# Load order, weight splitting, degree computation and hidden-state layout changed in a two-layer graph network kernel

## What was changed

The second tile of x is loaded ahead of the graph, whose matrix has a semaphore of its own. Two weights are split in iterations 2 and 3, the other five one per iteration from 6 to 10. Degrees, their scaling and a transposition move from iterations 1 to 4 to the last iterations. The bias row of the first convolution is made within iteration 0 and copied in iteration 1. ScalarE runs a sigmoid on one column at the start. The second convolution's products are written to PSUM with a stride of four elements, in time-major order, so that `h_hi` and `h_lo` are written without a transposition; the hidden buffer moves to another slice.

```diff
+W_EARLY, W_LATE = (0, 6), (1, 2, 3, 4, 5)
+W_ORDER = W_EARLY + W_LATE
+W_AT = (2, 3, 6, 7, 8, 9, 10)
-        cell1, tanh1, hid1 = gates[:, 1, F_, :], gates[:, 0, F_, :], c[:, 3, :]
+        cell1, tanh1, hid1 = gates[:, 1, F_, :], gates[:, 0, F_, :], c[:, W_EARLY[-1], :]
+        def by_batch(a):
+            return a.rearrange("p (t b) -> p b t", b=TB)
+        def flat_tile(h, t):
+            return h[:, ds(t, 1), :, :].rearrange("p a t b -> p (a t b)")
...
-                if k == 0:
+                if k == 1:
                     sp.dma_start(graph_sb[:], graph).then_inc(graph_loaded, 16)
-                    sp.dma_start(gcn_b_sb[:], gcn_b.partition_broadcast(P)).then_inc(graph_loaded, 16)
+                    sp.dma_start(gcn_b_sb[:], gcn_b.partition_broadcast(P)).then_inc(gcn_b_loaded, 16)
... GpSimd
-                if isinstance(i, int) and i == 2:
+                if isinstance(i, int) and i == NT - 1:
                     pool.wait_ge(deg_ready, 1)
                     nc.gpsimd.tensor_tensor(dinv[:], deg3[:, 3:4], mhalf[:, 0:1], ALU.pow)
...
-                    nc.gpsimd.tensor_tensor(tile_by_batch(h_lo, t),
-                                            hid1.rearrange("p (b t) -> p b t", b=TB),
-                                            tile_by_batch(h_hi, t).bitcast(f32),
+                    nc.gpsimd.tensor_tensor(flat_tile(h_lo, t), hid1, flat_tile(h_hi, t).bitcast(f32),
                                             ALU.subtract).then_inc(hid_lo_ready, 1)
-                if isinstance(i, int) and 2 <= i <= 5:
-                    for m in range(2 * i - 4, min(2 * i - 2, 7)):
-                        weights_lo(m)
+                if isinstance(i, int) and i in W_AT:
+                    weights_lo(W_AT.index(i))
... ScalarE
+            act.wait_ge(mhalf_ready, 1)
+            nc.scalar.activation(first_sigmoid[:], mhalf[:, 0:1], ACT.Sigmoid)
-                    nc.scalar.activation(tile_by_batch(h_hi, t), hid1.rearrange("p (b t) -> p b t", b=TB),
-                                         ACT.Copy).then_inc(hid_hi_ready, 1)
+                    nc.scalar.activation(flat_tile(h_hi, t), hid1, ACT.Copy).then_inc(hid_hi_ready, 1)
... VectorE
-            dve.wait_ge(row_bias_done, 1)          # before iteration 0; now in iteration 1, ahead of h1
-            nc.vector.tensor_copy(row_bias[:], ps[:, 7, 0:P])
-            nc.vector.tensor_scalar(neg_row_bias, ps[:, 7, 0:P], -1.0, None, ALU.mult)
-                if isinstance(i, int) and 1 <= i <= 4:
-                    if i == 1:
-                        degrees()
-                    elif i == 2:
-                        scale_graph(0)
-                    elif i == 4:
-                        scale_graph(1)
+                if isinstance(i, int) and i == NT - 2:
+                    degrees()
+                elif isinstance(i, int) and i == NT - 1:
+                    scale_graph(0)
+                elif isinstance(i, int) and i == NT + 1:
+                    scale_graph(1)
... TensorE
-                    m = nc.tensor.matmul(ps[:, bank, b * P:(b + 1) * P], data[:, b, :], moving, start=True, stop=True)
+                    out_at = by_batch(ps[:, bank, :])[:, b, :] if by_time else ps[:, bank, b * P:(b + 1) * P]
+                    m = nc.tensor.matmul(out_at, data[:, b, :], moving, start=True, stop=True)
-                    data_times(3, u2, adjT_mov, conv2_done)
+                    data_times(3, u2, adjT_mov, conv2_done, by_time=True)
-                if isinstance(i, int) and i == 3:
+                if isinstance(i, int) and i == NT:
                     nc.tensor.transpose(ps[:, 7, 0:P], norm[:, 0, :], ident[:]).then_inc(scaledT_done, 1)
```

More of the change, by code:

```diff
@@ L178, in gnn_kernel @@
         mhalf = sb("mhalf", [P, TB])
+        first_sigmoid = sb("first_sigmoid", [P, 1])
         deg3 = sb("deg3", [P, 4])
@@ L197, in gnn_kernel @@
         graph_loaded = sem("graph_loaded")
+        gcn_b_loaded = sem("gcn_b_loaded")
         x_dma = [sem(f"x_dma{k}") for k in range(7)]
@@ L282, in skewed_loop @@
         def skewed_loop(engine, body, n_stages, lead=0):
-            for i in range(n_stages):
-                body(i, 0, i)
-            with engine.Fori(n_stages, NT) as i:
+            peeled = max(n_stages, lead)
+            for i in range(peeled):
+                body(i, 0, min(i, n_stages - 1))
+            with engine.Fori(peeled, NT) as i:
                 body(i, 0, n_stages - 1)
@@ L379, in layernorm_rstd, with weights_lo @@
                 nc.gpsimd.tensor_tensor(shift[:], neg_mean[:], rstd[:], ALU.mult).then_inc(ln_ready, 1)
-            def weights_lo(m):
-                pool.wait_ge(w_hi_ready, m + 1)
+            def weights_lo(k):
+                m = W_ORDER[k]
+                pool.wait_ge(w_hi_ready, k + 1)
                 nc.gpsimd.tensor_tensor(w_lo[:, m, :], w_raw[:, m, :], w_hi[:, m, :].bitcast(f32),
@@ L403, in convolutions @@
                     pool.wait_ge(hid_hi_ready, t + 1)
-                    nc.gpsimd.tensor_tensor(tile_by_batch(h_lo, t),
-                                            hid1.rearrange("p (b t) -> p b t", b=TB),
-                                            tile_by_batch(h_hi, t).bitcast(f32),
+                    nc.gpsimd.tensor_tensor(flat_tile(h_lo, t), hid1, flat_tile(h_hi, t).bitcast(f32),
                                             ALU.subtract).then_inc(hid_lo_ready, 1)
-                if isinstance(i, int) and 2 <= i <= 5:
-                    for m in range(2 * i - 4, min(2 * i - 2, 7)):
-                        weights_lo(m)
-            for i in range(6):
-                convolutions(i, 0, i)
-            with pool.Fori(6, NT - 1) as i:
+                if isinstance(i, int) and i in W_AT:
+                    weights_lo(W_AT.index(i))
+            for i in range(W_AT[-1] + 1):
+                convolutions(i, 0, min(i, 5))
+            with pool.Fori(W_AT[-1] + 1, NT - 1) as i:
                 convolutions(i, 0, 5)
@@ L470, in _, with weights_hi @@
         def _(act):
-            def weights_hi(m):
-                if m == 0:
+            act.wait_ge(mhalf_ready, 1)
+            nc.scalar.activation(first_sigmoid[:], mhalf[:, 0:1], ACT.Sigmoid)
+            def weights_hi(k):
+                m = W_ORDER[k]
+                if k == 0:
                     act.wait_ge(lstm_loaded, 32)
@@ L543, in convolutions @@
                     act.wait_ge(hid_ready, t + 1)
-                    nc.scalar.activation(tile_by_batch(h_hi, t), hid1.rearrange("p (b t) -> p b t", b=TB),
-                                         ACT.Copy).then_inc(hid_hi_ready, 1)
[L546 to L549, removed]
+                    nc.scalar.activation(flat_tile(h_hi, t), hid1, ACT.Copy).then_inc(hid_hi_ready, 1)
+                if isinstance(i, int) and i in W_AT:
+                    weights_hi(W_AT.index(i))
+            skewed_loop(act, convolutions, 6, W_AT[-1] + 1)
             def slot(job, prev, run):
@@ L645, in _ @@
             hand_over(1)
-            dve.wait_ge(row_bias_done, 1)
-            nc.vector.tensor_copy(row_bias[:], ps[:, 7, 0:P])
-            nc.vector.tensor_scalar(neg_row_bias, ps[:, 7, 0:P], -1.0, None, ALU.mult).then_inc(row_bias_ready, 1)
-            dve.wait_ge(row_bias_ready, 1)
             dve.wait_ge(x_ready, 3)
             def degrees():
-                dve.wait_ge(graph_loaded, 32)
+                dve.wait_ge(graph_loaded, 16)
                 dve.wait_ge(ident_ready, 2)
@@ L684, in convolutions @@
                 if isinstance(i, int) and i == 5:
-                    dve.wait_ge(w_ready, 4)
+                    dve.wait_ge(w_ready, len(W_EARLY))
                 if isinstance(i, int) and i == 3:
@@ L724, in convolutions @@
                     t = i - 1
+                    if isinstance(i, int) and i == 1:
+                        dve.wait_ge(row_bias_done, 1)
+                        nc.vector.tensor_copy(row_bias[:], ps[:, 7, 0:P])
+                        nc.vector.tensor_scalar(neg_row_bias, ps[:, 7, 0:P], -1.0, None, ALU.mult
+                                                ).then_inc(row_bias_ready, 1)
+                        dve.wait_ge(row_bias_ready, 1)
                     dve.wait_ge(conv1_done, t + 1)
@@ L877, in _, with data_times @@
             adjT_mov = adj_sb[:, 1, :]
-            pe.wait_ge(graph_loaded, 32)
-            nc.tensor.matmul(ps[:, 7, 0:P], gcn_b_sb[:, 0, :], adjT_mov, start=True, stop=True).then_inc(row_bias_done, 1)
-            def data_times(bank, data, moving, done):
+            pe.wait_ge(graph_loaded, 16)
+            def data_times(bank, data, moving, done, by_time=False):
                 for b in range(TB):
-                    m = nc.tensor.matmul(ps[:, bank, b * P:(b + 1) * P], data[:, b, :], moving, start=True, stop=True)
+                    out_at = by_batch(ps[:, bank, :])[:, b, :] if by_time else ps[:, bank, b * P:(b + 1) * P]
+                    m = nc.tensor.matmul(out_at, data[:, b, :], moving, start=True, stop=True)
```

(7 more changed lines are left out.)

## The program it belongs to

```python
h = relu(layernorm(x))
h = relu(adj @ (h @ Wg0 + bg0))          # graph convolutions, per batch entry
h = relu(adj @ (h @ Wg1 + bg1))
for p in 1..4:                            # LSTM over windows of p time steps
    h[:, last step of each window] = lstm_last(Wih[p], Whh[p], windows(h, p))
x = x + h
h = relu(layernorm(x))
A = adj + I; deg = rowsum(A) + colsum(A) - diag(A)
h = (A * deg^-1/2 * deg^-1/2) @ h         # second layer
x = x + batchnorm(relu(batchnorm(h @ W1.T + b1)) @ W2.T + b2)
```

## The kernel as it stood

| | |
|---|---|
| median of three | 479.18 us (477.60 to 479.36) |
| profiled execution | 477.62 us, span of its trace 475.8 us |
| TensorE / VectorE / ScalarE / GpSimd busy in the span | 412.5 / 366.2 / 327.3 / 252.7 us |
| mean granted TensorE clock | 0.972 |
| first stage (convolutions, LSTM of window 1) | about 0 to 128 us of the span |
| TensorE / VectorE busy in the 17 us from 31 to 48 us | 15.77 / 15.03 us |
| TensorE / VectorE busy in the 20 us from 86 to 106 us | 19.64 / 13.76 us |
| TensorE / VectorE busy in the 22 us from 106 to 128 us | 18.59 / 7.85 us |
| an untransposed 128x512 operation: ScalarE eviction to `rec_hi` / GpSimd product | 0.59 / 1.28 us |

### Its profile

One profiled execution on the slowest core, in us unless ns is written; L12 is line 12 of the kernel. 1 busy time (PEld: TensorE's weight loads), 2 busy tenths in 40 slices (PEclk: granted clock), 3 DMA queues, 4 the chain that ended last, 5 costly groups with the idle time before them and its releaser, 6 DMA issues.

```text
span 475.8 us, 8808 instructions
## 1 busy us (share of the span) xinstructions
PE 412.5 (87%) x2317; PEld 333.4 (70%) x2317; DVE 366.2 (77%) x868; ACT 327.3 (69%) x627; POOL 252.7 (53%) x250
## 2 busy tenths in 40 slices
PE   1779999998899999889999989996688988869975
PEld 1567777786678877789998889996665655423344
DVE  4989999944376867777776677678889999966766
ACT  1358888888877665766676776774367777769734
POOL 2448666656575645546654456557676768510000
PEclk9999999999999999999999999999699999989988
DMA  7700000000000000000000000000000000000008
GB/s 264 300 1 0 1 0 0 0 1 1 1 0 0 0 3 0 0 1 0 1 1 0 0 2 1 1 2 0 1 1 1 1 0 1 0 0 1 0 30 323
DMA packets 3626, 11.20 MB, mean 24 GB/s; under 512 B 785, under 2 KB 1169, under 8 KB 3217
## 3 DMA queue, kind: packets, MB, share of 16 engines
q1 hardware_dynamic: 3600, 10.90, 6.1%
HBM read 6.71 MB, written 4.19 MB: 23 GB/s over the span
## 4 chain that ended last, share of the span: by engine, by line
DVE 32%; PE 24%; issue 20%; ACT 9%; POOL 9%; DVEq 2%; DMA 1%; POOLq 1%; ACTq 0%; SPq 0%
PE ps L892 6%; PE ps L894 6%; PE ps L893 6%; DVE c L774 5%; DVE gates L749 4%; POOL gates L436 3%; DVE gates L770 3%; DVE st L607 3%; PE ps L886 3%; ACT gates L486 3%; ACT gates L501 2%; DVE c L633 2%; DVE half L613 2%; DVE X L814 2%; POOL h_lo L404 2%
## 5 line engine op out<-in xcount | busy, mean ns | idle before, releaser
L486 ACT ACTIVATE gates<-ps,lstm_bias 128x256 f32<-128x256 f32 (+2 forms) x312 | 159.9, 560 | 22.6 <-PE ps L894 17.2
L892 PE MATMUL ps<-h_hi,w_hi 128*128 (+3 forms) x264 | 87.5, 331 | 10.4 <-ACT gates L486 10.4
L892 PE MATMUL ps<-rec_hi,w_hi 128*128 (+3 forms) x240 | 80.7, 336 | 7.7 <-DVE rec_lo L705 7.6
L893 PE MATMUL ps<-h_lo,w_hi 128*128 (+3 forms) x264 | 84.0, 318 | 0.0
L894 PE MATMUL ps<-h_hi,w_lo 128*128 (+3 forms) x264 | 83.9, 318 | 0.0
L749 DVE TENSOR_TENSOR gates<-gates 128x336 f32<-128x336 f32 (+2 forms) x72 | 45.5, 632 | 48.1 <-ACT gates L501 48.1
L894 PE MATMUL ps<-rec_hi,w_lo 128*128 (+3 forms) x240 | 79.2, 330 | 0.0
L893 PE MATMUL ps<-rec_lo,w_hi 128*128 (+3 forms) x240 | 79.1, 330 | 0.0
L501 ACT ACTIVATE gates<-c 128x336 f32 (+5 forms) x72 | 35.1, 487 | 59.2 <-DVE c L774 52.5
L429 POOL TENSOR_TENSOR rec_lo<-gates,rec_hi 128x256 f32 (+5 forms) x48 | 49.6, 1034 | 41.1 <-DVE rec_hi L753 41.1
L892 PEld LDWEIGHTS ps<-h_hi,w_hi 128*128 128x128 f32 x264 | 50.5, 191 | 18.8 <-issue 10.7
(11 more groups left out here) (97 smaller groups left out, 782.9 us busy)
## 6 DMA issues: line engine op xcount, KB each, us to landing
out<-X SPq DMA_DIRECT2D x6, 512.0 KB, 2.7
X<-x SPq DMA_DIRECT2D x2, 1024.0 KB, 13.5
c<-lstm_w SPq DMA_DIRECT2D x1, 1792.0 KB, 10.4
X<-x SPq DMA_DIRECT2D x3, 512.0 KB, 7.8
out<-X SPq DMA_DIRECT2D x4, 256.0 KB, 2.1
X<-x SPq DMA_DIRECT2D x2, 256.0 KB, 4.2
graph_sb<-graph SPq DMA_DIRECT2D x1, 256.0 KB, 2.9
lin_sb<-lin_w SPq DMA_DIRECT2D x2, 128.0 KB, 12.6
```

Source lines behind the costliest of these rows:

```text
L486: nc.scalar.activation(dst, ps[:, k_bank, 0:n], func, bias=bias).then_inc(done, 1)
L892: nc.tensor.matmul(out_at, w_hi[:, m, w], hi, start=start, stop=False)
L893: nc.tensor.matmul(out_at, w_hi[:, m, w], lo, start=False, stop=False)
```

## On the chip

The kernel needs nearly the same time, 0.27% more.

The kernel takes 479.21 us (median of 20, 477.64 to 480.68) against 477.63 us before on the same chip (median of 20): ratio 1.0027, 95% interval 1.0016 to 1.0039. No gain, and a loss of about 0.3%. The profiled execution took 478.68 us, with a span of 476.9 us and a mean granted clock of 0.972, as before.

What follows compares the result with a forecast made beforehand. VectorE was taken to bound the start and, with TensorE nearly full, the middle; the hidden state's round the end. 7 - 1.5 + 3.5 - 0.5 = 8.5 us gained gave 470.7 us, range 465.5 to 475.5.

Steps and rivals of the forecast that it cites:

- 7 us won at the start: Start, VectorE setting the pace: earlier tile load, degrees gone, fewer weights in iterations 2 to 5, table load gone; 7 us gained.
- 1.5 us lost to the weights in the middle: Middle: five weights return, one per tile, mostly beside VectorE's PSUM work; charged 0.3 us each, 1.5 us.
- 3.5 us won at the end: End, hidden state's round setting the pace: untransposed operations take 0.59 and 1.28 us, 0.8 us less per tile, 3.5 us.
- 0.5 us lost to the degrees there: End: the degrees moved there cost at most 0.5 us, VectorE being idle much of the time.
- the sentence on the middle: Middle, VectorE busy 37.54 of 38 us: shorter `h_hi` and `h_lo` take nothing off, so no gain was counted.
- The load order: Start: loading the second tile of x first gives back about 2 us of VectorE's 2.81 us wait.
- The other terms: Start: degrees gone 1.9 us; one weight fewer in iterations 2 and 3, about 1 us each; later weights and table load, 1 us.
- the wait with the longer idle time: End: VectorE's wait for the hidden state's round, 1.12 us on ScalarE and 1.56 us on GpSimd, taken to set the pace.
- The rival named: Second convolution: strided PSUM writes take twice 1.05 us per tile, about 16 us over 16 tiles, 487 us; chance of slower 0.04.
- two of the terms: The earlier tile load at the start, about 2 us, and the shorter hidden-state round at the end, 3.5 us.

## Looking back

### Why the prediction was wrong

The forecast was 470.7 us, from 7 us won at the start, 1.5 us lost to the weights in the middle, 3.5 us won at the end and 0.5 us lost to the degrees there. That is a gain of 8.5 us, taken off the 479.18 us of three executions; measured was a loss of 1.6, 479.21 us against 477.63 for the kernel before, each the median of twenty.

The step that failed is the sentence on the middle: that shorter `h_hi` and `h_lo` operations take nothing off where VectorE is the limit. They take nothing off, but they move. ScalarE's copy to `h_hi` went from 1.13 to 0.62 us, GpSimd's subtraction for `h_lo` therefore began earlier against VectorE's work: in one tile of the middle 0.12 us ahead of VectorE's `neg_mean`, where before it began 0.60 us behind it. `neg_mean` and `var_eps` are two instructions on four columns each, in a row in the layer norm. One of them, 0.16 us long before, then took 1.24 us in each of seven tiles, because it waited for GpSimd to end. VectorE was the engine that set the pace, so the tile's period, the time from the `h_lo` of one tile to that of the next, rose by the whole of it, from 6.11 to 7.21 us, 7.7 us in all from tile 1 to tile 8. This is the main cause of the missing gain, and it is shown: with one wait that lets GpSimd begin only after those two instructions, the changed kernel took 472.39 us, 0.9891 of the kernel before, at a period of 6.19 us. With the transposed layout put back alone it took 474.83 us; the layout alone, put into the kernel before, made that slower, 485.43 us.

The trace before held the warning. In the middle the normalisation took 2.06 us for four instructions that take 1.11 us alone, since GpSimd's gate product ran beside it, and `var_eps` ended only 0.4 us before the subtraction began. And at the start two instructions on four columns had already met this fate, beside the two weight subtractions of iteration 2 (timelines of VectorE and GpSimd before):

```profile
19.44 2.50 POOL L383 TENSOR_TENSOR w_lo<-c,w_hi 128x512 fp32r<-128x512 f32 x2
19.60 1.12 DVE L613 TENSOR_TENSOR half<-st 128x4 f32<-128x4 f32 x1
...
20.73 1.23 DVE L615 TENSOR_TENSOR half<-st 128x4 f32<-128x4 f32 x1
```

The Trainium skill, in "SBUF — State Buffer", section "SBUF: two separate sides", says that VectorE and GpSimd share a pair of SBUF ports under an exclusive lock: of a GpSimd instruction and a VectorE instruction that runs in a two-port mode or has two SBUF inputs (the latter only against a GpSimd instruction that reads SBUF), whichever starts first holds the pair for its whole instruction. By that rule an instruction of any length can pay up to the whole of GpSimd's, and the trace agrees: 0.16 became 1.24 us beside a subtraction of 1.33 us. `var_eps` has two SBUF inputs; `neg_mean` has one, and no trace shows in which mode it ran.

The start won 5.4 us by tile 1, not 7. The load order, counted at 2 us, brought 0.1: the wait for the second tile, 2.81 us, turned into one of 2.98 us for the third, whose statistics began at 10.89 instead of 11.01 us. The prediction took it that the next chunks come close behind; they did not. The other terms carry the gain. VectorE began the statistics of the fifth tile 1.36 us earlier than before (17.34 against 18.70 us), with the degrees gone; of the sixth 2.77 us and of the seventh 3.80 us earlier, with one weight subtraction instead of two in iterations 2 and 3; and ScalarE the first gates 5.08 us earlier (28.31 against 33.39 us), with the 1.28 us table load ahead of them gone.

The end won 0.8 us, not 3.5. The layout is worth little there: with the transposed layout put back the last seven tiles took 34.45 us (87.65 to 122.10) against 33.49 with the change. The hidden state's round did get shorter, but a second round of almost the same length ran beside it: gates on TensorE, the second convolution, ScalarE's `rec_hi`, VectorE's `rec_lo`, and gates again. The first gate product of a tile in the timelines of TensorE, before:

```profile
112.95 0.50 PE L892 MATMUL ps<-rec_hi,w_hi 128*128 128x512 f32 x1 [0.52 <-DVE rec_lo L705]
...
117.64 0.50 PE L892 MATMUL ps<-rec_hi,w_hi 128*128 128x512 f32 x1 [1.43 <-DVE rec_lo L705]
```

and after, with the eviction and the low part that release it:

```profile
115.91 0.50 PE L907 MATMUL ps<-rec_hi,w_hi 128*128 128x512 f32 x1 [0.52 <-DVE rec_lo L715]
...
119.18 0.60 ACT L554 ACTIVATE rec_hi<-ps 128x512 fp32r<-128x512 f32 x1
...
119.81 0.69 DVE L715 SCALAR_TENSOR_TENSOR rec_lo<-ps,rec_hi 128x512 fp32r<-128x512 f32 x1 [1.96 <-ACT rec_hi L554]
...
120.55 0.50 PE L907 MATMUL ps<-rec_hi,w_hi 128*128 128x512 f32 x1 [1.42 <-DVE rec_lo L715]
```

4.69 us before, 4.64 us after. That this second round sets the pace there is read from these waits; no run tested it. The prediction followed the wait with the longer idle time and did not ask which wait comes next.

The rest held or was small. The weights were charged at 1.5 us. From tile 1 to tile 8 the kernel before took 42.79 us; with five weights there and the transposed layout put back it took 44.15 us, 1.4 more, and with the new layout and the subtraction held back 43.31 us, 0.5 more. So the charge was right or somewhat high. They are not to blame for the period: split early again, with the rest of the change in place, they left it at 7.22 us, and the kernel took 483.07 us. The degrees cost nothing at the end: the tile in which they are made took 5.79 us (`h_lo` at 99.79 and 105.58 us), 5.78 us before. The rival named, that strided PSUM writes double the second convolution, did not come: its eight matrix passes for a tile took 1.05 us before and after.

What stays open: with the subtraction held back the last `h_lo` begins 6.4 us earlier than before (119.43 against 125.83), but the span ends only 4.9 us earlier. The 1.5 us between them lie behind the stage and were not followed; twenty executions of the changed kernel alone differ by up to 3.0 us, so a difference of this size between two single traces may be scatter.

### What to carry to other kernels

A faster operation also starts its successor earlier: before shortening one, look at what the engine that shares a resource with the bottleneck will then be beside. Here one wait on the engine with idle time was worth about 1.4%, as it kept GpSimd behind two very short VectorE instructions. And where a wait is shortened or a round cut, price the second longest first: the next tile's load and the second round gave back most of what two of the terms promised.

### What the runs showed of the hardware

- A VectorE instruction on four columns that reads and writes SBUF can wait for a running GpSimd operation as a long one does: 0.15 us became 1.24 us. Either kind was caught, `neg_mean` (one tensor operand) and `var_eps` (two). Which one was a matter of hundredths: where `neg_mean` began 0.01 us ahead of GpSimd it was over in 0.16 us, and `var_eps` waited 1.24 us, as in this timeline of the kernel after:

```profile
86.64 0.16 DVE L639 TENSOR_SCALAR neg_mean<-half 128x4 f32<-128x4 f32 x1
86.65 1.27 POOL L419 TENSOR_TENSOR h_lo<-c,h_hi 128x512 f32 x1 [0.79 <-ACT h_hi L560]
86.71 1.24 DVE L640 TENSOR_TENSOR var_eps<-half 128x4 f32<-128x4 f32 x1
```

- VectorE instructions that read PSUM ran beside GpSimd's `h_lo` subtraction at their own length, 0.67 to 0.68 us, in the kernel with the subtraction held back.
- Once there, the stall stayed: in the kernel after seven tiles in a row came every 7.2 us. It ended in the first iteration behind VectorE's loop, where `neg_mean` and `var_eps` were over (begun at 93.66 and 93.73 us) when the subtraction began at 93.86 us. What sets the phase was not tried.
- With the layout alone put into the kernel before, TensorE worked until 40.1 us, was idle for 3.24 us, and came back with matrix passes that began 0.42 us apart (43.93 and 44.35 us) instead of 0.23 (50.84 and 51.07); the granted clock from 43.3 to 46 us was 0.50, the lower of its two levels, 1.2 GHz.
